# Adding x inside PSUM during the sort: the first layer's dense sum moved from VectorE to TensorE and ScalarE

## The diff under test

For the first 54 blocks (steps 0 to 26, added three steps later), `product` has one more matmul: the identity as weights and the block of x, 128x512 in float32, accumulated in the same bank. VectorE's `add` returns at once for these blocks, and ScalarE copies the finished bank to the output rows in a new `rows_out`. The two `rows_out` of a step stand in ScalarE's order behind `sort_copy` and before `copy`. From block 54 on all is as before.

```diff
+        SUMMED = 2 * (SORTED_AT + 8)
...
             def add(b):
                 n = parts_of(b)
+                if b < SUMMED:
+                    return
+                if b == SUMMED:
+                    wait(v, d1_ready, b)
                 wait(v, d1_mm, b + 1)
...
+            def rows_out(b):
+                if b >= SUMMED:
+                    return
+                wait(a, d1_mm, b + 1)
+                if b >= 4:
+                    a.wait_ge(dense_out[b % 4], 16 * (b // 4))
+                nc.scalar.activation(rows_o[:, b % 4, :, 0:P], rows4(banks[4 + b % 4][:, :]), ACT.Copy).then_inc(d1_ready.sem, 1)
...
-            run_steps(PAIRS, [(0, lambda t: sort_copy(a, t)), (2, lambda t: copy(2 * t)), (1, lambda t: relu(2 * t)),
-                              (0, lambda t: nd.root(a, t)),
+            run_steps(PAIRS, [(0, lambda t: sort_copy(a, t)), (3, lambda t: rows_out(2 * t)), (3, lambda t: rows_out(2 * t + 1)),
+                              (2, lambda t: copy(2 * t)), (1, lambda t: relu(2 * t)), (0, lambda t: nd.root(a, t)),
                               (2, lambda t: copy(2 * t + 1)), (1, lambda t: relu(2 * t + 1))])
...
                 nc.tensor.matmul(bank[0:n, :], ones3[0:3, 0:n], bias_parts[0:3, 0, :], start=True, stop=False)
+                if b < SUMMED:
+                    nc.tensor.matmul(bank[:, :], ident[:, :], x0_slots[b % 12], start=False, stop=False)
```

## The computation

```python
h = jnp.maximum(_layernorm(x, axis=-1), 0.0)
x = x + _L0_gnn_ref(h, src, dst, L0_gnn_W, L0_gnn_b)
# _L0_gnn_ref:
gathered = H[dst]
agg = jax.ops.segment_max(gathered, src, num_segments=N)
H_neigh = jnp.where(deg[:, None] > 0, agg, 0.0)
H_concat = jnp.concatenate([H, H_neigh], axis=1)
return H_concat @ W.T + b
```

## Where the time went without the edit

| | before |
|---|---|
| time, median of 3 | 3023.56 us (3021.63 to 3023.91) |
| the profiled execution's own time | 3029.46 us |
| its span | 3027.7 us |
| busy share of the span | PE 61%, DVE 76%, ACT 63%, POOL 70% |
| mean granted TensorE clock | 0.781 |
| last `add` of the dense part begins | 577.55 us |
| last gather (line 594) of the first layer begins | 545.69 us |
| first row moments of the edge part | 579.44 us |

### Its profile

How to read it: one execution, slowest core, us unless ns; L and a number is a source line. 1 busy time by engine, 2 the same in 40 slices (tenths; PEclk the granted TensorE clock), 3 DMA queues, 4 the chain that set the end, 5 groups by cost and what they waited for, 6 DMA issues and landing times. The chain is left out here.

```text
span 3027.7 us, 42015 instructions
## 1 busy us (share of the span) xinstructions
PE 1860.5 (61%) x9549; PEld 1412.6 (47%) x9549; DVE 2305.8 (76%) x8951; ACT 1892.5 (63%) x5901; POOL 2116.1 (70%) x1971
## 2 busy tenths in 40 slices
PE   2768999776663566666656666743666663444453
PEld 1546676666653455444444444222666552222231
DVE  7998888676663999999999999576888874333332
ACT  1557999886662677777777777843777772222221
POOL 6775777288888777777777777775555527777777
PEclk9778999999896777888888777955887886555555
DMA  4768999566564778777777665077444433222222
GB/s 124 243 220 272 303 301 300 184 103 89 89 90 66 198 222 208 213 212 211 214 212 211 214 212 180 24 237 231 113 115 122 123 85 99 83 82 86 85 84 61
DMA packets 373302, 493.79 MB, mean 163 GB/s; under 512 B 65813, under 2 KB 194635, under 8 KB 373054
## 3 DMA queue, kind: packets, MB, share of 16 engines
q1 hardware_dynamic: 288382, 388.81, 41.5%
q0 software_dynamic: 84672, 102.29, 17.0%
HBM read 259.57 MB, written 232.90 MB: 163 GB/s over the span
## 5 line engine op out<-in xcount | busy, mean ns | idle before, releaser
L1180 POOL DMA_INDIRECT rows_ab<-state,src_row_t x392 | 395.0, 1008 | 288.5 <-ACT na_h L284 120.6
L755 POOL DMA_INDIRECT state<-rows_ab,end_t x196 | 304.9, 1555 | 113.8 <-ACT rows_ab L723 54.3
L910 PE MATMUL bank<-m1w,feat_a 128*128 128x128 f32 x1568 | 276.7, 334 | 161.0 <-DVE feat_b L819 105.2
L910 PEld LDWEIGHTS bank<-m1w,feat_a 128*128 128x128 f32 x1568 | 262.8, 248 | 226.0 <-issue 163.5
L245 DVE BATCH_NORM_STATS2 ne_stat<-rows_ab 128x6 f32<-128x128 f32 x392 | 85.2, 280 | 318.8 <-DMA rows_ab<-state,src_row_t 318.7
L937 POOL DMA_INDIRECT rows_o<-state,src_t x196 | 202.3, 1032 | 106.3 <-ACT nb_h L284 52.5
L268 ACT ACTIVATE ne_small<-ne_small,eps_col 128x4 f32<-128x4 f32 (+1 forms) x147 | 43.4, 295 | 351.4 <-DVE ne_small L263 351.4
L678 POOL DMA_INDIRECT src_row_t<-row_of,src_t x196 | 215.0, 1097 | 64.0 <-issue 64.0
L284 ACT ACTIVATE na_h<-xin,nd_small 128x128 f32<-128x128 f32 x528 | 234.8, 625 | 37.6 <-DVE nd_small L277 37.6
L594 POOL DMA_INDIRECT hidden<-e_rows,idx_t x196 | 195.8, 999 | 81.8 <-issue 59.5
L669 POOL DMA_INDIRECT row_of<-end_rows,end_t x196 | 203.2, 1037 | 59.8 <-issue 59.8
(11 more groups left out here) (242 smaller groups left out, 6631.0 us busy)
## 6 DMA issues: line engine op xcount, KB each, us to landing
state<-rows_o SPq DMA_DIRECT2D x244, 260.0 KB, 3.9
state<-xin SPq DMA_DIRECT2D x195, 256.0 KB
out_x<-feat_cd SPq DMA_DIRECT2D x195, 256.0 KB
rows_ab<-state SPq DMA_DIRECT2D x131, 260.0 KB, 4.3
xin<-in_x SPq DMA_DIRECT2D x131, 256.0 KB, 4.8
mask<-mask_line SPq DMA_DIRECT2D x196, 128.0 KB, 3.3
xin<-state SPq DMA_DIRECT2D x98, 256.0 KB, 2.7
xin<-state SPq DMA_DIRECT2D x64, 260.0 KB, 4.6
```

Of the source, the lines that this page charges most:

```text
L755: pool.indirect_dma_start(out=state, out_offset=index_of(end_t[:, 0, :], c, g), in_=messages[c % 4][:, g, :], in_offset=None, compute_op=A ...
L910: last = nc.tensor.matmul(banks[2 + b % 2][0:n, g * P:(g + 1) * P], feat_a[:, b % 2, g * P:g * P + n], W["m1w"][:, :], start=True, stop=True)
L1180: pool.indirect_dma_start(out=rows_ab[:, s, g, 0:width], out_offset=None, in_=source, in_offset=index_of(src_row_t[:, :], c, g), bounds_ch ...
```

## Timing with the edit

The kernel needs nearly the same time, 0.24% more.

The changed kernel takes 3030.89 us, the median of 8 runs (3025.92 to 3036.81), against 3024.15 us for the kernel before in the same rounds. The ratio is 1.0024, with a 95% interval of 1.0013 to 1.0035: slower by a quarter of a per cent.

What follows compares the result with a forecast made beforehand. VectorE, busiest during the sort, would be relieved, but TensorE's loop with ScalarE would grow to about 9.6 us and bind. About +8 us to the sort's end and +4 behind it make +12: 3035 us, range 3012 to 3050.

Steps and rivals of the forecast that it cites:

- The dense part's end sets the rest: After the sort: gathers end some 30 us before the dense part, so its gain or loss reaches the kernel's end.
- The loop would be 9.6 us: TensorE's turn-to-turn loop during the sort: 6.98 us, plus 1.0 of ScalarE and 2.1 or more of TensorE, about 9.6.
- ScalarE's term: In TensorE's loop during the sort: two row copies on ScalarE add 1.0 us a step.
- Short steps stretch by 17 us in all: During the sort: short steps, 5.2 to 9.3 us before, stretch to 9.6, some 17 us in all.
- long ones give back 0.8 each: During the sort: long steps give back about 0.8 us each with VectorE's sums gone.
- +8 us to the end of the sort: Through the sort's end: stretched short steps, relieved long ones and steps outside the loop make about +8 us.
- +4 us behind the sort: Up to step 29: steps bound by TensorE and ScalarE grow, those bound by index work shrink, about +4 us.
- the sum of +12 us: Whole kernel: about +8 us to the sort's end and about +4 in the steps behind it.
- The strongest other side: During the sort: TensorE keeps full clock, loop near 8 us, most of 18 steps times 1.2 us gained; about 3008 us.
- a clear gain: Whole kernel: faster by over 0.2%, chance 0.22.

## Review

### Why the prediction was right

The prediction was slower by 0.4%, 3035 us in a range of 3012 to 3050. The kernel took 3030.89 us, 1.0024 times the time before (1.0013 to 1.0035). The direction held, and so did the mechanism: TensorE's loop with ScalarE, made longer by the moved work, takes over from VectorE. The sizes were less good. The loss is 6.7 us where 11 to 12 were forecast, and both parts of that sum, the sort and the steps behind it, were too large.

**The main cause.** While the sort runs, TensorE goes round a closed loop in each of 16 steps: it turns the sort's keys, waits until ScalarE has copied them and then its own columns, does its matmuls for two blocks, and only then reaches the next turn, which VectorE's next stretch of the sort waits for. The change put two ScalarE copies (0.95 us) inside the wait, which went from 1.18 to 2.16 us, and two matmuls behind it, each of which lengthens its block by 0.5 us at full clock. The turns then came every 9.25 us on average. With VectorE's sums cut to one column and nothing added, they came every 8.20 us. So TensorE's loop was the longer one, and the time that VectorE was freed of turned into waiting. The 16 turns took 138.72 us in place of 132.28. In the stretch from 77 to 210 us TensorE had waited 26.3 us for VectorE and 17.6 for ScalarE; now it waited none for VectorE and 32.4 us for ScalarE.

**What shows it.** With the same work on every engine and only the two copies moved to the end of ScalarE's step, the wait was 1.18 us again, the turns took 125.66 us and the kernel 3021.93 us, no slower than before (ratio 0.9998, 0.9988 to 1.0008, wholly below the interval of the change). With the copies left in place and the identity matmul taken out it took 3023.69 us (0.9993, 0.9983 to 1.0002). With the matmul alone and VectorE's sums left in, it took 3027.00 us (1.0007, 0.9996 to 1.0018), which is told apart neither from no change nor from a part of the loss. So the loss of the change needs both the matmul's work and the copies inside the loop: taking away either removes it.

**Point by point.**

- *The dense part's end sets the rest.* Right as far as it can be seen. The last sum came 4.3 us later, the first scatter 5.5 us later, and the last layer's scatter still began 5.3 us later. The 1.2 us between the first two were not traced. The medians differ by 6.7 us; the two traced executions ended only 1.6 us apart, as the last scatter, whose code did not change, ran 3.7 us longer in the one of the kernel before.
- *The loop would be 9.6 us: 6.98 us, and 1.0 of ScalarE and 2.1 of TensorE on top.* These terms add up to 10.1 us, and not to 9.6. Measured were 9.25 us on average (138.72 / 15): 8.06 us in four intervals, 9.6 to 9.8 in eleven. Of the intervals read in order of time, the one of 8.06 us is all at full clock (2.4 GHz, granted 1.00) and the one of 9.72 has a part at the lower level (1.2 GHz, granted 0.82 on average). ScalarE's term was right, as the wait grew by 0.98 us. TensorE's was twice too large at full clock: each new matmul takes 0.96 us, near the 1.03 us taken for it, but a block grew only from 2.20 to 2.70 us, as the matmuls behind the new one followed each other more closely.
- *Short steps stretch by 17 us in all, long ones give back 0.8 each.* This term missed by most. The eight short intervals from turn to turn, in which VectorE has one to eight pairs to do, took 74.2 us in place of 65.9, which is 8.3 more. The prediction counted from VectorE's own short steps, 5.2 us upwards, but from turn to turn even the shortest had taken 6.98 us (it became 9.72), because TensorE's loop already bound them: in six of the eight the turn stood directly behind TensorE's own work. The seven long intervals between them gave back 1.9 us in all, about 0.3 each: some late ones shrank (10.43 to 8.06), an early one grew (8.01 to 9.67).
- *+8 us to the end of the sort.* Too large: 2.9 us, by the row moments of the step after the sort. The first turn came 1.1 us earlier, the 15 intervals added 6.4, and the sort's last stretch, which has no turn behind it and keeps VectorE's relief, gave back 2.4.
- *+4 us behind the sort.* Too large: 1.3 us from there to the last sum (356.92 us before, 358.26 after). In place of the sum of +12 us stand 4.3 us.
- *The strongest other side: a loop near 8 us lets 18 steps gain 1.2 us each, 3008 us.* The loop was 8.06 us at full clock, but the gain was not to be had even without it. With VectorE's sums cut to one column and nothing added anywhere, the last turn came 9.8 us early and not 21.6, and the kernel took 3023.02 us (0.9997, 0.9987 to 1.0007). SyncE stores GpSimd's gathered edge rows in a fixed order with everything else, and waited 50.5 us for gathers, which come one every 1.3 us on average. The sorted keys were final at 213.14 us, were queued behind such stores and left at 223.85, against 224.99 before. With one store fewer in every fourth step they left at 211.98 us and the kernel took 3012.39 us (0.9959, 0.9946 to 0.9972); the same thinning on the kernel before changed nothing (0.9998, 0.9989 to 1.0006). So a clear gain from relieving VectorE was blocked by a second floor, which the kernel before stood about 1 us above. The prediction did not have this floor, and gave a clear gain a chance of 0.22.

The floor did not cause the loss: the changed kernel's SyncE never waited for a gather. It shifts by some 2 us from kernel to kernel (the keys left at 221.67 us in the kernel without the identity matmul), but no variant of this change gained clearly while the stores stood as they did.

### What to carry to other kernels

An engine at 95% busy that gives up work is worth only the distance to the next loop. So follow one step round each engine that hands work to it and back, and add the moved work to that loop. Here TensorE's loop was 6.98 us in the step with its shortest interval, against 8.8 us from turn to turn on average, and the margin was smaller than the work added. Take the base of such a sum from turn to turn, and not from the busiest engine's own steps. Where moved work stands counts as much as how much it is: put it behind the last hand-over of the step, not between a hand-over and the next. Before counting on a gain, look at engines with a pace of their own and at the queue that serves them in a fixed order; a trace without waits there may be 1 us from having them.

### What the runs showed of the hardware that was not expected

- With the identity matmul in place TensorE's clock was higher, and taking it out slowed what was left. Between 77 and 210 us the granted clock was 0.87 with the change and 0.74 with the identity matmul taken out of it; it was 0.80 in the kernel before and 0.88 with the identity matmul alone added to that. Without it the loop was 8.63 us in the step shown, where 7.2 had been worked out at full clock. The Trainium skill, page "TensorE: Matmul & The Clock Gate", section "Part 1: The HAM clock gate", describes a gate that grants the clock by how busy TensorE has been recently. The direction agrees in both pairs. Across the pairs busy time does not order the clocks: the kernel before was granted 0.80 with TensorE 88.0 us busy in that stretch, the change without the matmul 0.74 with 95.3 us busy, though a slower clock itself makes busy time longer. What set the clock there is not shown.
- A float32 matmul with the identity as one operand and 512 columns takes 0.96 us from start to start at full clock, but lengthened a block only by 0.5 us: 2.70 us from one bias matmul to the next with it, 2.20 without. The first weight load of the product came at 108.65 us, while the new matmul ran; in the kernel before it started together with the product, at 118.09. That this is the whole of the difference is not shown.
- GpSimd's gathers of 128 edge rows follow each other mostly every 1.25 us (0.95 us each and 0.30 between), and every 1.29 to 1.31 us on average from 90 to 220 us, in every kernel traced. No change on the other engines altered that by more than this.
